# Adding the residual and all sixteen experts' rows in the output tensor by transfers, with expert 1's transposes moved into expert 0's second layer

## The chip, the cores and the metric

The kernel runs on one core of a Trainium2 chip. The metric is device time in microseconds (us) of one execution, the median of several. The engines are TensorE (PE, with its weight loads PEld), VectorE (DVE), ScalarE (ACT), GpSimd (POOL) and SyncE (SP, which here only issues transfers). A "q" behind a name (SPq, POOLq) is that engine's instruction queue.

## The reference, cut to what matters

A cross-attention, a linear attention and a transformer block with a mixture of experts follow each other on 1024 rows of 512 numbers. The change touches the last part alone, the experts and the sum that ends the kernel:

```python
ln2 = _layernorm(hidden_after_attn, ln2_weight, ln2_bias).reshape(-1, H_)
probs = jax.nn.softmax(ln2 @ router_weight.T, axis=-1)
top_p, top_i = jax.lax.top_k(probs, TOP_K)            # 2 of 16 experts for each row
cap = int(np.ceil(T * TOP_K / E * CAP_FACTOR))        # 160 slots for each expert
...
buf = buf.at[exp_idx, pos_c].add(ln2[tok] * keep[:, None].astype(dtype))
h1 = jax.nn.gelu(jnp.einsum('ech,efh->ecf', buf, moe_w1))   # 512 -> 1024
h2 = jnp.einsum('ecf,ehf->ech', h1, moe_w2)                 # 1024 -> 512
out_ent = h2[exp_idx, pos_c] * (gate * keep.astype(dtype))[:, None]
moe_out = jnp.zeros((T, H_), dtype).at[tok].add(out_ent)
return hidden_after_attn + moe_out.reshape(S_, B_, H_)
```

That result is added to the x that entered the block. So each row of the output is x + hidden_after_attn + the weighted rows of its two experts.

## The kernel before, in words

Each engine has a program of its own, written out by hand; semaphores (`s["name"]`) order them, and an engine works strictly in the order of its program. P is 128, D is 512, NT is 8 row tiles, FK is 8 pieces of the hidden width 1024, E is 16, CAP is 160 and REM is 32 (the slots of an expert beyond the first 128).

Up to the router, attention and normalisation leave three things behind: x_all (the x that the block is added to), z3_all (hidden_after_attn) and z5 (the rows normalised for the experts). A DRAM buffer `acc` of 1024 + 160 rows collects the sum: SP writes x_all into it (L362), POOL adds z3_all to it by an accumulating transfer (L1151). Its last 160 rows are a dump for slots that hold no row; SP fills them with zeros early (L351, L352), in the same queue as the zero fill of `dispatched` and the loads of the context tiles.

POOL scatters z5, with the row number and the gates, into the DRAM table `dispatched` by 16 indirect transfers (L1160). SP waits for all of them (L371, L372), then loads expert 1's rows (load_rows, L377 and L378), the tables of row numbers and gates (L383, and L385 four times) and, by way of a DRAM bounce, the slots of expert 15's rows (L387, L389).

Expert 0 doesn't go through `dispatched`: TensorE gathers its rows by one-hot matmuls (hot, L757) into banks 0 to 3, and DVE copies them out with scale and bias (inputs_first, L1613). For the others TensorE transposes the loaded rows (buf_t, L789 and L790; the helper's line is L419) and DVE copies them out (inputs, L1606).

For one expert TensorE does layer1 (L800, eight pieces f of four matmuls in fp32; the output alternates between banks 2 and 3, so piece f waits for the gelu of piece f - 2, semaphore m_act), then layer2: remainder (L809, the last 32 slots) and main_rows (L819 to L821, the first 128 slots, with operands split into a high and a low part, three matmuls for each f). The next expert's buf_t is put between layer1 and layer2, so that DVE's copies run beside layer2. The first two experts are peeled, and there the order is

`layer1(0, 0), layer2(0, 0), buf_t(0, 1), layer1(0, 1), buf_t(1, 0), layer2(0, 1)` (L860).

ACT, for each expert (L1057 to L1087): the high parts of W2 (L1061, the first two ahead, the others in between), for each f the gelu (L1067) and the high part of h1 (L1069), then, once the gates are there (m_gate), the scaled remainder (L1083) and the scaled main rows (L1086, which waits for m_l2, the end of main_rows). Only then come the next expert's weights and gelus.

DVE, for each expert: split (the low parts, L1636 and L1638), the next expert's inputs, gate_of (L1599, which gives m_gate) and outputs (L1624, three additions that finish the remainder). For expert 0, slot_tables (L1580 to L1587, which waits for the tables, meta_in) stands between inputs and gate_of, since the gates come out of it. inputs_first is followed by last_table (L1571 to L1573), and expert 1's part by hot_tables (L1593): both serve expert 15 alone.

POOL, for experts 0 to 14: two indirect transfers that add the remainder's rows (L1172) and the main rows (L1177) to `acc` at the rows named in `tokens`. The transfers of expert e wait until those of e - 1 have landed.

Expert 15 is added another way. Its layer2 does main_rows first and the remainder last; ACT and DVE split both into a high and a low part (L1077, L1656), and TensorE multiplies them by one-hot matrices for the eight row tiles (combine, L846 and L847, 32 matmuls). Meanwhile SP has waited for expert 14's additions and loads `acc` back into x_all (L408, eight transfers); DVE adds each product to it (L1661), and SP stores each tile to the output (L411) and waits for all eight.

## Time and profile before

| what | value |
|---|---|
| runs | 701.25, 701.38, 701.88 us (median 701.38) |
| the profiled execution: its own time | 701.39 us |
| its span, first to last instruction | 699.3 us |
| around the span | 2.09 us |
| PE busy (weight loads beside it) | 657.6 us, 94% (512.3 us, 73%) |
| DVE, ACT, POOL busy | 439.1, 290.2, 102.2 us (63%, 41%, 15%) |
| mean granted TensorE clock, as a share of full speed | 0.978 |

How to read it: a busy engine is no proof of a bound, since the share is a mean over stages with different limits. The rows further down come from the timeline (instructions in order of time, with the idle time of the engine before them and what ended it), the chain that ended last (the work that set the end, followed back), tables of short windows (busy time and granted clock) and the summaries of one source line. A span on POOL is rough: for an indirect transfer the instruction ends before its data have landed.

### The profile page before, as it was taken

Reading aid. Unit: us, or ns where it says so; the run is one execution under the profiler, and the core shown is the slowest. Engines: PE = TensorE matmul, PEld = TensorE weight load, DVE = VectorE, ACT = ScalarE, POOL = GpSimd, SP = SyncE. Lnnn points to the kernel's source line nnn. Section 1 sums busy time; section 2 is a strip of 40 time slices with the busy share of each in tenths; the row PEclk is TensorE's granted clock in tenths of the full one; section 3 lists DMA queues with packets and bytes.
Section 4 is the critical chain, followed back from the end, with each engine's and each line's share of the span. In section 5 each row is a group of like instructions: output and inputs, shape, how many; then the busy total and the mean of one; then the engine's idle time right before and its main releaser. Section 6 shows DMA issues by size and latency. Waiting matters only on the chain.

```text
span 699.3 us, 11481 instructions
## 1 busy us (share of the span) xinstructions
PE 657.6 (94%) x4115; PEld 512.3 (73%) x4115; DVE 439.1 (63%) x1050; ACT 290.2 (41%) x686; POOL 102.2 (15%) x107
## 2 busy tenths in 40 slices
PE   6978999999999999999589888999999999999997
PEld 2725767585776757889468776888888888888885
DVE  0048755656565557758865754867767676767763
ACT  0243422212132236542733433555555555555550
POOL 0022010110201000000101460311111111111110
PEclk9999999999999999999889799999999999999999
DMA  8969945426062400133200796988888888888734
GB/s 295 427 234 388 283 188 202 144 111 231 23 255 66 189 1 1 61 120 123 120 1 1 248 289 152 391 308 293 291 293 288 286 292 284 286 287 282 261 80 179
DMA packets 34089, 144.38 MB, mean 206 GB/s; under 512 B 9749, under 2 KB 11669, under 8 KB 27277
## 3 DMA queue, kind: packets, MB, share of 16 engines
q1 hardware_dynamic: 28860, 132.97, 52.1%
q0 software_dynamic: 5200, 11.03, 7.2%
q8 instruction: 18, 0.29, 0.2%
q14 instruction: 11, 0.08, 0.0%
HBM read 123.16 MB, written 21.05 MB: 206 GB/s over the span
## 4 chain that ended last, share of the span: by engine, by line
PE 61%; issue 27%; DVE 6%; POOL 3%; ACT 2%; DMA 1%; POOLq 0%; DVEq 0%; SPq 0%
PE bank L800 20%; PE bank L819 5%; PE bank L809 4%; PE bank L821 4%; PE bank L820 4%; PE bank L419 3%; PE bank L769 2%; PE bank L428 2%; PE bank L757 1%; PE bank L606 1%; POOL x_all L1123 1%; PE bank L607 1%; PE bank L608 1%; POOL rstd L1105 1%; PE bank L530 1%
## 5 line engine op out<-in xcount | busy, mean ns | idle before, releaser
L800 PE MATMUL bank<-scratch,stream 128*128 128x160 f32 x1024 | 145.0, 303 | 3.9 <-DVE scratch L1606 2.3
L800 PEld LDWEIGHTS bank<-scratch,stream 128*128 128x128 f32 x1024 | 142.5, 192 | 6.7 <-DVE scratch L1606 2.6
L1636 DVE TENSOR_TENSOR w2lo<-stream,w2hi 128x512 fp32r<-128x512 f32 x128 | 87.9, 686 | 38.6 <-ACT w2hi L1061 38.6
L1061 ACT ACTIVATE w2hi<-stream 128x512 fp32r<-128x512 f32 x128 | 77.0, 614 | 0.0
L819 PE MATMUL bank<-w2hi,h1hi 128*128 128x512 f32 x128 | 52.0, 406 | 0.4 <-ACT scratch L1067 0.4
L1638 DVE TENSOR_TENSOR h1lo<-scratch,h1hi 128x128 fp32r<-128x128 f32 x128 | 37.4, 292 | 21.1 <-ACT h1hi L1069 21.0
L1172 POOL DMA_INDIRECT acc<-late,tokens x15 | 20.3, 1354 | 205.8 <-DVE late L1624 205.8
L821 PE MATMUL bank<-w2hi,h1lo 128*128 128x512 f32 x128 | 50.1, 391 | 0.0
L820 PE MATMUL bank<-w2lo,h1hi 128*128 128x512 f32 x128 | 49.8, 389 | 0.0
L874 ACT ACTIVATE stage<-bank 128x512 f32<-128x512 f32 x18 | 10.8, 598 | 86.6 <-PE bank L419 84.4
L1105 POOL TENSOR_TENSOR rstd<-ve,mhalf 128x1 f32<-128x1 f32 x24 | 13.2, 549 | 225.1 <-DVE ve L1195 225.1
L1067 ACT ACTIVATE scratch<-bank 128x160 f32<-128x160 f32 x128 | 37.0, 289 | 16.6 <-PE bank L800 16.6
L530 PE MATMUL bank<-WqkvHi,opThi 128*128 128x512 f32 x96 | 39.4, 410 | 2.8 <-DVE opTlo L1251 2.8
L1624 DVE SCALAR_TENSOR_TENSOR late<-bank,stageB,late 32x512 f32<-32x512 f32 x45 | 33.6, 747 | 12.8 <-ACT late L1083 11.7
L1069 ACT ACTIVATE h1hi<-scratch 128x128 fp32r<-128x128 f32 x128 | 39.6, 310 | 4.1
L1606 DVE TENSOR_SCALAR scratch<-bank,vec 128x128 f32<-128x128 f32 x120 | 33.6, 354 | 8.1 <-PE bank L790 7.6
L532 PE MATMUL bank<-WqkvHi,opTlo 128*128 128x512 f32 x96 | 37.9, 395 | 0.0
L531 PE MATMUL bank<-WqkvLo,opThi 128*128 128x512 f32 x96 | 37.8, 394 | 0.0
L819 PEld LDWEIGHTS bank<-w2hi,h1hi 128*128 128x128 f32 x128 | 24.0, 188 | 17.7 <-issue 12.6
L1086 ACT ACTIVATE late<-bank,stageB 128x512 f32<-128x512 f32 x15 | 10.3, 685 | 56.4 <-PE bank L821 56.4
L460 PE MATMUL bank<-stage,scratch 128*128 128x128 f32 x256 | 32.6, 284 | 0.0
L460 PEld LDWEIGHTS bank<-stage,scratch 128*128 128x128 f32 x256 | 31.4, 201 | 0.5 <-issue 0.5
(243 smaller groups left out, 1222.3 us busy)
## 6 DMA issues: line engine op xcount, KB each, us to landing
stream<-w SPq DMA_DIRECT2D x32, 2048.0 KB, 8.3
stream<-ctx_tr SPq DMA_DIRECT2D x8, 2048.0 KB, 7.7
stream<-ctx_nat SPq DMA_DIRECT2D x8, 2048.0 KB, 7.7
dispatched<-stageB SPq DMA_DIRECT2D x1, 5120.0 KB, 29.1
late<-dispatched SPq DMA_DIRECT2D x15, 256.0 KB
stream<-wqkv SPq DMA_DIRECT2D x1, 3072.0 KB, 22.9
stage<-phi SPq DMA_DIRECT2D x8, 256.0 KB, 7.5
acc<-x_all SPq DMA_DIRECT2D x1, 2048.0 KB, 7.2
```

Of the source, the lines that this page charges most:

```text
L460: last = nc.tensor.matmul(psA0[:, et * P:(et + 1) * P], Mqk[:, k, et * P:(et + 1) * P], z1T[:, k * P:(k + 1) * P], start=(k == 0), stop=(k ...
L530: nc.tensor.matmul(psB[w], hi, WqkvHi[:, k, c], start=(k == 0), stop=False)
L531: nc.tensor.matmul(psB[w], hi, WqkvLo[:, k, c], start=False, stop=False)
L532: last = nc.tensor.matmul(psB[w], lo, WqkvHi[:, k, c], start=False, stop=(k == DK - 1))
L800: last = nc.tensor.matmul(bank[2 + f % 2][:, 0:CAP], W1[q][:, k, f * P:(f + 1) * P], bufT[q][:, k, :], start=(k == 0), stop=(k == DK - 1))
L819: nc.tensor.matmul(out, h1hi[:, f, :], w2hi[:, f, :], start=(f == 0), stop=False)
L820: nc.tensor.matmul(out, h1hi[:, f, :], w2lo[:, f, :], start=False, stop=False)
L821: last = nc.tensor.matmul(out, h1lo[:, f, :], w2hi[:, f, :], start=False, stop=(f == FK - 1))
L1061: nc.scalar.activation(w2hi[:, f, :], W2[q][:, f, :], ACT.Copy).then_inc(s["m_w2hi"], 1)
L1069: nc.scalar.activation(h1hi[:, f, :], h1T[:, f, 0:P], ACT.Copy).then_inc(s["m_h1hi"], 1)
L1636: v.tensor_tensor(w2lo[:, f, :], W2[q][:, f, :], w2hi[:, f, :].bitcast(F32), ALU.subtract).then_inc(s["m_w2lo"], 1)
L1638: v.tensor_tensor(h1lo[:, f, :], h1T[:, f, 0:P], h1hi[:, f, :].bitcast(F32), ALU.subtract).then_inc(s["m_h1lo"], 1)
```

## The change

1. The sum is formed in the output tensor instead of `acc`: x_all is written there, z3_all and the rows of all sixteen experts are added there. Slots without a row get the row number 4095 (formerly one of the dump rows), and the transfers skip numbers above 1023. The two zero fills of the dump rows go.
2. Expert 15 is handled as the others: remainder first, then main_rows, ACT's two scaled copies, DVE's three additions, POOL's two transfers. combine, its split parts, the loads back, the additions on DVE, the eight stores, and expert 15's tables (last_table, hot_tables, the DRAM bounce) go. SP ends with a wait for the last rows.
3. The first piece of layer1 of expert 0 takes its four matmuls in the order in which DVE's copies are ready (2, 3, 0, 1) and waits for each copy alone, instead of for all four.
4. buf_t(0, 1), the transposes of expert 1's rows, stands after the third of the eight pieces of main_rows(0, 0) instead of after the eighth.

The diff, cut to its core:

```diff
-            sp.dma_start(acc[ROWS:ROWS + P, :], zeros).then_inc(s["zeroed"], 16)
-            sp.dma_start(acc[ROWS + P:ROWS + CAP, :], zeros[0:REM, :]).then_inc(s["zeroed"], 16)
...
-            sp.dma_start(acc[0:ROWS, :].rearrange("(r p) d -> p r d", p=P), x_all[:, :, :]).then_inc(s["acc_in"], 16)
+            sp.dma_start(out_dram, x_all[:, :, :]).then_inc(s["acc_in"], 16)
...
-            sp.wait_ge(s["r_tables"], 7)
-            sp.dma_start(last_dram.rearrange("o (p r) -> p (o r)", p=P), last1).then_inc(s["last_in"], 16)
-            sp.wait_ge(s["last_in"], 16)
-            sp.dma_start(last_slots, last_dram.broadcast_to([P, ROWS])).then_inc(s["last_in"], 16)
...
+            sp.wait_ge(s["acc_in"], 16)
             sp.wait_ge(s["rows_out0"], 32 * (E // 2))
-            sp.wait_ge(s["rows_out1"], 32 * (E // 2 - 1))
-            for r in range(NT):
-                sp.dma_start(x_all[:, r, :], acc[r * P:r * P + P, :]).then_inc(s[f"acc_back{r // 4}"], 16)
-            for r in range(NT):
-                sp.wait_ge(s["g_out"], r + 1)
-                sp.dma_start(out_dram[:, r, :], x_all[:, r, :]).then_inc(s["stored"], 16)
-            sp.wait_ge(s["stored"], 16 * NT)
+            sp.wait_ge(s["rows_out1"], 32 * (E // 2))
...
-            def layer1(i, q):
+            def layer1(i, q, first=False):
                 e = i * 2 + q
-                wait(pe, "m_bufe", e + 1)
+                if not first:
+                    wait(pe, "m_bufe", e + 1)
...
-                    for k in range(DK):
+                    order = (2, 3, 0, 1) if first and f == 0 else range(DK)
+                    for k in order:
+                        if first and f == 0 and k != order[-1]:
+                            pe.wait_ge(s["r_hot"], NT + order.index(k) + 1)
+                        elif first and f == 0:
+                            pe.wait_ge(s["m_bufe"], 1)
...
-            def main_rows(i, q):
+            def main_rows(i, q, pieces=range(FK)):
...
-            layer1(0, 0), layer2(0, 0), buf_t(0, 1), layer1(0, 1), buf_t(1, 0), layer2(0, 1)
+            layer1(0, 0, first=True)
+            pe.wait_ge(s["m_act"], FK)
+            pe.wait_ge(s["w2_in0"], 16)
+            remainder(0, 0), main_rows(0, 0, range(3)), buf_t(0, 1), main_rows(0, 0, range(3, FK))
+            layer1(0, 1), buf_t(1, 0), layer2(0, 1)
...
-            layer1(i, 0), buf_t(i, 1), layer2(i, 0), layer1(i, 1), layer2(i, 1, last=True)
-            combine(0, 0), combine(0, 1), combine(0, 2)
-            for r in range(NT):
-                combine(1, r)
-                r + 3 < NT and combine(0, r + 3)
+            layer1(i, 0), buf_t(i, 1), layer2(i, 0), layer1(i, 1), layer2(i, 1)
...
-                if last:
-                    wait(act, "scattered", 16 * NT * TOPK)
-                    for part, done in enumerate(("m_l2", "m_rem")):
-                        wait(act, done, e + 1)
-                        nc.scalar.activation(last_hi[part][:, :], bank[5 + 2 * part][:, :], ACT.Copy,
-                                             scale=gate_now[q][:, part:part + 1]).then_inc(s["f_hi"], 1)
-                    return
...
-            pool.dma_start(acc[0:ROWS, :].rearrange("(r p) d -> p r d", p=P), z3_all, accum_op=ALU.add).then_inc(s["acc_sum"], 16)
-            pool.wait_ge(s["zeroed"], 64)
+            pool.dma_start(out_dram, z3_all, accum_op=ALU.add).then_inc(s["acc_sum"], 16)
+            pool.wait_ge(s["zeroed"], 32)
...
-            for e in range(E - 1):
+            for e in range(E):
...
-                    out=acc, out_offset=bass.IndirectOffsetOnAxis(ap=tokens[0][:, e:e + 1], axis=0),
-                    in_=rows_out[q][:, 0, :], in_offset=None, compute_op=ALU.add,
+                    out=out_rows, out_offset=bass.IndirectOffsetOnAxis(ap=tokens[0][:, e:e + 1], axis=0),
+                    in_=rows_out[q][:, 0, :], in_offset=None, bounds_check=ROWS - 1, oob_is_err=False, compute_op=ALU.add,
...
-                    v.tensor_scalar(spare[:, i, :], meta[i][:, :, 0], 0.0, dump[i], ALU.is_equal, ALU.mult)
+                    v.tensor_scalar(spare[:, i, :], meta[i][:, :, 0], 0.0, float(NO_SLOT), ALU.is_equal, ALU.mult)
...
-                for k in range(DK):
+                for k in (2, 3, 0, 1):
                     last = v.tensor_scalar(bufT[0][:, k, :], bank[k][:, 0:CAP], vec[:, V_W2 + k:V_W2 + k + 1],
                                            vec[:, V_B2 + k:V_B2 + k + 1], ALU.mult, ALU.add)
-                last.then_inc(s["m_bufe"], 1)
+                    last.then_inc(s["m_bufe" if k == 1 else "r_hot"], 1)
...
-            inputs_first(), last_table()
+            inputs_first()
...
-            hot_tables()
...
-            split(i, 0), inputs(E - 1, 1), gate_of(E - 2, 0), outputs(i, 0), split(i, 1), gate_of(E - 1, 1)
-            for part in range(2):
-                dve.wait_ge(s["f_hi"], part + 1)
-                v.scalar_tensor_tensor(out=last_lo[part][:, :], in0=bank[5 + 2 * part][:, :], scalar=gate_now[1][:, part:part + 1],
-                                       in1=last_hi[part][:, :].bitcast(F32), op0=ALU.mult, op1=ALU.subtract).then_inc(s["f_lo"], 1)
-            for r in range(NT):
-                dve.wait_ge(s[f"acc_back{r // 4}"], 64)
-                dve.wait_ge(s["c_sum"], r + 1)
-                v.tensor_tensor(x_all[:, r, :], bank[LAST_BANK[r]][:, :], x_all[:, r, :], ALU.add).then_inc(s["g_out"], 1)
+            split(i, 0), inputs(E - 1, 1), gate_of(E - 2, 0), outputs(i, 0), split(i, 1), gate_of(E - 1, 1), outputs(i, 1)
```

## Rows read from the trace of the kernel before

**Rows 1.** Chain that ended last, in order of time: start us, us, what.

```profile
451.35 8.79 PE bank L800 x64
...
670.96 8.81 PE bank L800 x64
```

**Rows 2.** Timeline of the end: start, us, engine, line [idle before, releaser].

```profile
663.34 1.92 PE L809 MATMUL bank<-stream,scratch 128*32 128x512 f32 x16
...
670.57 0.39 PE L821 MATMUL bank<-w2hi,h1lo 128*128 128x512 f32 x1
...
671.00 0.69 ACT L1086 ACTIVATE late<-bank,stageB 128x512 f32<-128x512 f32 x1 [4.06 <-PE bank L821]
...
671.96 1.54 POOL L1177 DMA_INDIRECT acc<-late,tokens  x1 [0.59 <-ACT late L1086]
...
676.87 3.66 SPq L408 DMA_DIRECT2D x_all<-acc  x8
...
680.15 0.50 PE L819 MATMUL bank<-w2hi,h1hi 128*128 128x512 f32 x1 [0.40 <-ACT scratch L1067]
```

**Rows 3.** The same timeline: the eight stores of the output.

```profile
690.92 6.08 SPq L411 DMA_DIRECT2D out<-x_all  x8
```

**Rows 4.** Timeline of the first two experts, TensorE and SP.

```profile
412.73 8.96 PE L800 MATMUL bank<-scratch,stream 128*128 128x160 f32 x64 [1.59 <-DVE scratch L1613]
...
423.94 0.50 PE L819 MATMUL bank<-w2hi,h1hi 128*128 128x512 f32 x1
...
424.35 0.73 SPq L378 DMA_DIRECT2D late<-dispatched  x1
...
425.61 3.06 SPq L385 DMA_DIRECT2D stageB<-dispatched  x4
...
426.11 0.39 PE L819 MATMUL bank<-w2hi,h1hi 128*128 128x512 f32 x1
...
429.55 0.60 PE L419 MATMUL bank<-cst,late 128*128 128x128 f32 x4
...
432.58 10.67 PE L800 MATMUL bank<-scratch,stream 128*128 128x160 f32 x64 [2.33 <-DVE scratch L1606]
```

**Rows 5.** Timeline of the same stretch, VectorE and ScalarE.

```profile
430.29 2.24 DVE L1606 TENSOR_SCALAR scratch<-bank,vec 128x128 f32<-128x128 f32 x8 [7.59 <-PE bank L790]
...
432.45 0.37 DVE L1580 TENSOR_SCALAR stageB<-stageB,cst 128x16 f32<-128x16 f32 x2
...
433.94 0.68 ACT L1083 ACTIVATE late<-bank,stageB 32x512 f32<-32x512 f32 x1 [11.57 <-DVE stageB L1599]
...
436.14 0.28 ACT L1067 ACTIVATE scratch<-bank 128x160 f32<-128x160 f32 x1
```

**Rows 6.** Windows: stretch, length, PE busy (count), granted clock, DMA share, GB/s.

```profile
411.40:412.20 0.80, 0.00 (x0) 1.00 1.10 343
...
432.40:432.80 0.40, 0.21 (x1) 0.50 0.75 184
...
435.60:436.00 0.40, 0.40 (x4) 0.77 0.66 183
```

**Rows 7.** The summary of line L385 (tables), its transfers from issue to landing.

```profile
DMA to landing us min/median/max: 2.3/2.7/3.0
```

**Rows 8.** Timeline after expert 1's additions, VectorE: hot_tables and what follows.

```profile
449.71 2.30 DVE L1593 TENSOR_SCALAR hot_last<-wloop,cst 128x1024 fp32r<-128x1024 f32 x2
452.62 0.69 DVE L1636 TENSOR_TENSOR w2lo<-stream,w2hi 128x512 fp32r<-128x512 f32 x1 [0.62 <-ACT w2hi L1061]
```

**Rows 9.** The summary of line L66, the program's end: count, duration ns, starts us.

```profile
L66 POOLq DRAIN  x1: 7097/7097/7097, 671.7 to 671.7; - x1
...
L66 SPq DRAIN  x1: 13/13/13, 699.1 to 699.1; - x1
```

**Rows 10.** The summary of line L1177, its transfers from issue to landing.

```profile
DMA to landing us min/median/max: 4.9/8.6/10.3
```

**Rows 11.** The page's DMA issues: POOL's scatter with a bounds check.

```profile
dispatched<-qbuf,scat POOLq DMA_INDIRECT x16, 13.2
```

More of the change, by code:

```diff
@@ L56 @@
 C_TOK = C_IOTA + CAP
-C_DUMP, C_LAST = C_TOK + NT, C_TOK + NT + 2
-C_END = C_LAST + 2
+C_END = C_TOK + NT
 KW = P + HG
@@ L134, in build @@
         WprojLo = over("WprojLo", "late", 4096, [REP, D])
-        hot_last = [over(f"hot_last{i}", "late", 4096 + i * ROWS, [ROWS]) for i in range(2)]
-        last_slots = wloop[:, 4096:4096 + ROWS]
         bufT = [scratch[:, 640 * q:640 * q + 640].rearrange("p (k c) -> p k c", k=DK) for q in range(2)]
@@ L159, in build @@
         z5 = z5w[:, :, 0:D]
-        last_hi = [over(f"last_hi{i}", "qbuf", 2 * i * D, [D]) for i in range(2)]
-        last_lo = [over(f"last_lo{i}", "qbuf", (2 * i + 1) * D, [D]) for i in range(2)]
         h1lo = over("h1lo", "WoutHi_place", 0, [FK, P])
@@ L201, in build @@
         token1 = cst[:, C_TOK:C_TOK + NT]
-        dump = [cst[:, C_DUMP + i:C_DUMP + i + 1] for i in range(2)]
-        last_slot = [cst[:, C_LAST + i:C_LAST + i + 1] for i in range(2)]
         def small(name, n, dt=F32):
@@ L224, in build @@
         top8, idxf = table(3, 0, 64), table(3, 64, 16)
-        topp, pos, slot, keep, t16, slotf, keep_last = (table(3, 256 + 16 * i, 16) for i in range(7))
-        last1 = table(3, 432, 8)
+        topp, pos, slot, keep, t16, slotf = (table(3, 256 + 16 * i, 16) for i in range(6))
         meta = [table(0, 64 * i, 64).rearrange("p (e c) -> p e c", e=E) for i in range(2)]
@@ L810, in remainder @@
                 last.then_inc(s["m_rem"], 1)
-            def main_rows(i, q):
+            def main_rows(i, q, pieces=range(FK)):
                 e = i * 2 + q
-                wait(pe, "m_main", e - 1)
-                for f in range(FK):
+                if 0 in pieces:
+                    wait(pe, "m_main", e - 1)
+                for f in pieces:
                     wait(pe, "m_h1lo", e * FK + (f + 1))
@@ L821, in main_rows, with layer2 @@
                     last = nc.tensor.matmul(out, h1lo[:, f, :], w2hi[:, f, :], start=False, stop=(f == FK - 1))
-                last.then_inc(s["m_l2"], 1)
-            def layer2(i, q, last=False):
+                if FK - 1 in pieces:
+                    last.then_inc(s["m_l2"], 1)
+            def layer2(i, q):
                 wait(pe, "m_act", (i * 2 + q) * FK + FK)
                 wait(pe, f"w2_in{q}", i * 16 + 16)
-                if last:
-                    main_rows(i, q), remainder(i, q)
-                else:
-                    remainder(i, q), main_rows(i, q)
-            def combine(part, r):
-                out = bank[LAST_BANK[r]][:, :]
-                if part == 0:
-                    if r == 0:
-                        pe.wait_ge(s["m_hot"], 2)
-                        pe.wait_ge(s["f_lo"], 1)
-                        pe.wait_ge(s["m_main"], E - 1)
-                        pe.wait_ge(s["m_t2e"], E - 1)
-                    if r == NT - 1:
-                        pe.wait_ge(s["f_lo"], 2)
-                elif r == 0:
-                    pe.wait_ge(s["f_lo"], 2)
-                hot = hot_last[part][:, r * P:r * P + P]
-                nc.tensor.matmul(out, hot, last_hi[part][:, :], start=(part == 0), stop=False)
-                last = nc.tensor.matmul(out, hot, last_lo[part][:, :], start=False, stop=(part == 1))
-                if part:
-                    last.then_inc(s["c_sum"], 1)
+                remainder(i, q), main_rows(i, q)
             def pair(i):
@@ L1055, in _, with expert @@
                     nc.scalar.activation(pexp[:, c], lsh[:, c], ACT.Exp).then_inc(s["d_exp"], 1)
-            def expert(i, q, last=False):
+            def expert(i, q):
                 e = i * 2 + q
@@ L1091, in _ @@
                 expert(i, 0), expert(i, 1)
-            expert(E // 2 - 1, 0), expert(E // 2 - 1, 1, last=True)
+            expert(E // 2 - 1, 0), expert(E // 2 - 1, 1)
         @block_.gpsimd
@@ L1587, in slot_tables @@
                 link(v.tensor_tensor(gates.rearrange("p e w -> p w e"), chosen, gate1, ALU.add))
-            def hot_tables():
-                dve.wait_ge(s["last_in"], 32)
-                for i in range(2):
-                    v.tensor_scalar(hot_last[i][:, :].rearrange("p (r t) -> p r t", r=NT), last_slots.rearrange("p (t r) -> p r t", r=NT),
-                                    last_slot[i], None, ALU.is_equal).then_inc(s["m_hot"], 1)
             def gate_of(e, q):
```

21 lines of the change are left out of this document (5 added, 16 removed).

## The prediction

> **What bounds the kernel now.** I read the chain that ended last first. From expert 2 on it holds TensorE's instructions and nothing else: layer1 of expert 2 begins at 451.35, that of expert 15 at 670.96, thirteen experts of 16.89 us each [rows 1]. The reader is to see that this stretch has no waits, so an edit there is worth nothing, and what is won before 451.35 arrives at the end in full. That leaves two places: the two peeled experts, where TensorE stops, and what follows expert 15's layer1, where the last transfer sets the end.
>
> At the front I read TensorE's timeline and then ScalarE's. TensorE stops twice, 1.59 us before expert 0's layer1 (for DVE's four copies) and 2.33 us before expert 1's (for DVE's eight copies of the transposed rows) [rows 4]. Expert 1's layer1 then takes 10.67 us where one takes 8.79 [rows 1, 4]. Two things lie in that excess: the granted clock is 0.50, the lower of its two levels (1.2 GHz instead of 2.4), from about 432.4 to 435.8 [rows 6], and ScalarE hands back the first gelu only at 436.14 + 0.28 = 436.42, before which piece 2 can't start [rows 5]. From there six pieces of 8.79 / 8 = 1.10 us end at 443.0, and the layer's row ends at 432.58 + 10.67 = 443.25. So at the end of this layer it is ScalarE's lateness that counts. ScalarE was late because its L1083 waited for the gates until 433.94, and the gates came from VectorE's tables, begun at 432.45 behind its copies [rows 5].
>
> At the end I read the timeline and the rows of the program's end: layer2 from 680.15, the first store at 690.92, eight stores, the end of the span at 699.3 [rows 2, 3].
>
> **The front, step by step.** Order of piece 0: the fourth copy still ends where it did, but three of the four matmuls are done by then. 32 matmuls take 8.96, one 0.28; the gain is 0.84 [rows 4], so main_rows begins at 423.94 - 0.84 = 423.10. Three pieces take 426.11 - 423.94 = 2.17, and TensorE comes to the transposes at 425.27.
>
> There it must wait for expert 1's rows, a wait the trace of before does not show: SP issues them from 424.35, once POOL's scatters have landed, which the change doesn't move. They landed by 429.55 at the latest, where the transposes run without a wait [rows 4], and hardly before 424.35 + 2.3 = 426.65 (the quickest of the next transfers [rows 7]). I take 2.7 (their median) and a little for the longer issue: 427.2. So TensorE stops 1.9 us (1.4 to 4.3), with the five last pieces of main_rows queued behind. Transposes 430.29 - 429.55 = 0.74, five pieces 429.55 - 426.11 = 3.44: layer1 of expert 1 begins at 431.4 instead of 432.58, with no wait for VectorE, whose 2.24 of copies lie beside the five pieces. Two pieces end at 433.6.
>
> VectorE's copies end at 427.2 + 0.74 + 2.24 = 430.2. Then come the tables, which wait for their own transfers: these are issued until 425.61 + 3.06 = 428.67 and take 2.3 to 3.0 [rows 4, 7]. Counted from the last issue's begin (3.06 / 4 = 0.77 earlier) or from its end, the last lands between 430.2 and 431.7; I take 430.9. From the tables' begin to L1083 it was 433.94 - 432.45 = 1.49, so L1083 runs at 432.39; the first gelu 436.14 - 433.94 = 2.20 later ends at 434.87. Main_rows is over by then, so ScalarE's L1086 doesn't wait. Piece 2 starts at 434.87 instead of 436.42. **The front gives 1.55 us**, between 0.75 (tables at 431.7) and 2.2 (tables at 430.2). Most of what is cleared on TensorE is thus not cashed: the next late thing is the gates.
>
> **The end, step by step.** All other experts do remainder, then main rows: 670.57 - 663.34 = 7.23 from the first matmul to the last. Expert 15's last now starts at 680.15 + 7.23 = 687.38; ScalarE's copy follows after 671.00 - 670.57 = 0.43, at 687.81; POOL's transfer after 671.96 - 671.00 = 0.96, at 688.77 [rows 2]. The remainder's copy, VectorE's three additions and POOL's first transfer lie beside main_rows, as for expert 14. The landing of expert 14's last rows was seen by SP 676.87 - 671.96 = 4.91 after that, when no weights were loading: 693.7. But the program ends only when every engine has drained, and POOL's drain, entered behind that same transfer, ended at 671.7 + 7.1 = 678.8, 6.84 after the transfer's begin and 1.9 after the landing [rows 9]. Before, this was long over when the stores came; now it is last: 688.77 + 6.84 = 695.6. From SP's own drain to the end of the span it is 0.2 [rows 9]: 695.8. **The end gives 3.5 us** (699.3 - 695.8).
>
> The Trainium skill (DMA: Bandwidth & Descriptors, Anatomy of one DMA — SWDGE path) fits a POOL transfer as 2.0 us plus its bytes at 436 GB/s, an estimate of 2.6 us for these 256 KB. By it the landing would come 2.3 sooner, and with POOL's drain as far behind it as before the time would be 694.0; the row has 4.91, and I keep the row.
>
> **What costs nothing.** Skipped row numbers: at least 2560 - 2048 = 512 of the slots are empty, so the transfers get smaller, and the loop hides them as before. SP's bounce for expert 15's slots stood behind the tables' loads; without it the loads for expert 2 leave earlier, and they are not needed before 451.35. last_table is three short operations on VectorE, which next waits for the first gelu. hot_tables' 2.30 end about when ScalarE's weights arrive, for which VectorE waits another 0.62 [rows 8]. If that cover were gone, removing them would be a further gain of at most 2.3. Writing x and z3 to the output instead of `acc` moves the same bytes at the same places. The zero fills stood ahead of a context tile in SP's queue, of which TensorE had no need yet; nothing but a gain could come of it.
>
> **The sum.** 699.3 - 1.55 - 3.5 = 694.25, plus 2.09 around the span (701.39 - 699.3): **696.3 us**. The profiled execution's 701.39 stands at the median of the runs, 701.38.
>
> **Rivals.** *The landing alone ends it.* POOL's drain might have waited on something of that moment. Then the span ends 0.2 after 693.7, and the time is 694.4. For it: no row names what the drain waits for. Against: it outlasted the instruction's own 1.54 by 5.3 us on an otherwise idle POOL. Chance 0.17.
>
> *The moved transposes only move the stop.* The stop inside main_rows may cost the clock as the 2.33 one did; the 1.59 one at 411 did not [rows 4, 6], and 1.9 lies between. At the lower level for as long as there, 3.4 us, TensorE loses 1.7: layer1 of expert 1 begins at 433.1, pieces 0 and 1 end at 435.3, and the front keeps 1.1. If the rows land at 429.55 as well, layer1 begins at 433.7 at full clock and 435.4 at half, the two pieces end at 437.6, and the front loses 1.2: 701.39 - 3.5 + 1.2 = 699.1. The middle is a front worth nothing: 697.9. Chance 0.13.
>
> *The last rows land late, and it is slower.* The only other transfers with a bounds check, POOL's scatters, took 13.2 [rows 11], and additions under weight loads up to 10.3 [rows 10]. Each microsecond beyond 4.9 is one at the end, with the drain behind it: from 10.0 on nothing is won, from 11.4 it is slower by more than 0.2%, at 13.2 the time is 704.6. Against: the scatters stood sixteen in a queue beside weight loads, and at the end nothing else moves. Chance 0.05. The Trainium skill (DMA: Bandwidth & Descriptors, Issuing engine by pattern) says that transfers from Sync are generally faster than GpSimd's, a rule against this exchange; here it is one POOL transfer against a chain of loads, matmuls, additions and eight stores.
>
> **How the numbers follow.** The forecast has 0.60, the rivals 0.17, 0.13 and 0.05, and 0.05 is left for a gain eaten by something unnamed, with a time within 0.2% (1.4 us, about what a measurement of this kernel can tell from no change). Faster: 0.60 + 0.17 + 0.13 = 0.90; same 0.05; slower 0.05. The range reaches down to the landing alone with a front of 2.1 (693.9) and up to a front that loses 0.7 (698.6).
>
> **What would show it.** Right: TensorE idle some 1.9 us before L419 near 425; no wait before expert 1's layer1; L1083 near 432.4, begun when the tables have landed; each later expert's layer1 about 1.5 earlier; POOL's last transfer near 687.2; POOL's drain last, some 6.8 after it; the span about 694.2. Wrong: a drain that ends with the landing, a granted clock of 0.50 in main_rows of expert 0, the last rows landing later than 6 us after issue, or any wait in the loop of experts 2 to 13.

## The result, and the profile after

| | before | after |
|---|---|---|
| time, median of 13 runs each (lowest to highest) | 702.89 us (701.25 to 704.92) | 699.6 us (696.84 to 700.45) |
| ratio after / before, 95% interval | | 0.9948 (0.9935 to 0.9961) |
| profiled execution: own time; span | 701.39; 699.3 | 699.65; 697.8 |

The change gains 0.5%, where 0.72% (5.05 us) was forecast, and the 699.6 lies 1.0 us above the range. The 13 runs of before, its first three among them, have a median 1.5 us above that of those three alone.

I cut both traces at the same instructions: G, the start of the gather's second half (the x32 group on TensorE, whose code is the same in both); X2 and X15, where layer1 of experts 2 and 15 starts on TensorE's timeline; and the end of the span.

| us | start to G | G to expert 0's layer1 | G to X2 | X2 to X15 | X15 to end | span |
|---|---|---|---|---|---|---|
| before | 406.52 | 6.21 | 44.67 | 219.61 | 28.50 | 699.3 |
| after | 408.29 | 5.25 | 44.33 | 219.62 | 25.56 | 697.8 |

So the span's -1.5 is +1.77 ahead of G, where nothing that TensorE does was changed, -0.34 in the front and -2.94 at the end. The loop between has not moved by more than 0.01.

The front, first on TensorE's timeline of the changed kernel (start, us, engine, line, operation; in brackets the idle time before it and what ended it):

```profile
413.54 0.67 PE L785 MATMUL bank<-scratch,stream 128*128 128x160 f32 x3 [0.63 <-DVE scratch L1558]
...
429.82 0.66 PE L398 MATMUL bank<-cst,late 128*128 128x128 f32 x4 [2.59 <-DMA late<-dispatched]
...
430.34 0.59 PE L805 MATMUL bank<-w2hi,h1hi 128*128 128x512 f32 x1
...
435.46 1.79 PE L785 MATMUL bank<-scratch,stream 128*128 128x160 f32 x12
```

The order of piece 0 did what it says: 0.63 of idle time instead of 1.59 [rows 4], and main_rows begins 0.82 sooner after G (16.60 instead of 17.42; 0.84 was forecast). The 2.33 ahead of expert 1's layer1 are gone, and 2.59 stand ahead of the transposes instead. The five pieces that follow them run at the lower level of the clock (1.2 GHz), as the windows of the same trace show (stretch, length, busy time and count of PE, PEld, DVE, ACT, POOL, then the granted clock, DMA share, GB/s):

```profile
428.29:430.29 2.00, 0.47 (x4) 0.47 (x5) 0.00 (x0) 0.00 (x0) 0.00 (x0) 1.00 0.70 44
430.29:432.29 2.00, 2.00 (x8) 1.61 (x7) 1.66 (x7) 0.00 (x0) 0.00 (x0) 0.57 0.56 23
432.29:434.29 2.00, 2.00 (x6) 1.56 (x6) 0.88 (x7) 0.00 (x0) 0.00 (x0) 0.58 0.94 222
434.29:436.29 2.00, 2.00 (x13) 1.77 (x12) 1.15 (x8) 0.92 (x2) 0.00 (x0) 1.00 0.75 278
```

Beside that, the chain of the gates, on the timelines of SP, VectorE and ScalarE:

```profile
425.91 0.33 SPq L365 DMA_DIRECT2D late<-dispatched  x1
426.28 0.72 SPq L366 DMA_DIRECT2D late<-dispatched  x1
427.05 0.43 SPq L371 DMA_DIRECT2D stageB<-dispatched  x1
427.53 3.56 SPq L373 DMA_DIRECT2D stageB<-dispatched  x4
...
430.63 2.24 DVE L1551 TENSOR_SCALAR scratch<-bank,vec 128x128 f32<-128x128 f32 x8 [6.97 <-PE bank L769]
433.98 0.26 DVE L1532 TENSOR_SCALAR stageB<-stageB 128x16 f32<-128x16 f32 x2 [1.12 <-DMA stageB<-dispatched]
...
435.37 0.68 ACT L1041 ACTIVATE late<-bank,stageB 32x512 f32<-32x512 f32 x1 [12.04 <-DVE stageB L1544]
435.96 0.66 ACT L1044 ACTIVATE late<-bank,stageB 128x512 f32<-128x512 f32 x1
436.53 1.14 ACT L1026 ACTIVATE w2hi<-stream 128x512 fp32r<-128x512 f32 x2
437.57 0.28 ACT L1032 ACTIVATE scratch<-bank 128x160 f32<-128x160 f32 x1
```

The reader is to see two things that end together. TensorE's pieces 0 and 1 take 2.33 (as in the later profile of this kernel) from 435.46, to 437.8. ScalarE's first gelu is through at 437.85; it comes behind L1041, which waited for the gates. These wait 1.12 for the tables, where VectorE did not have to wait before [rows 5].

The end, the timeline and then the rows of the program's end (count, duration in ns, starts in us):

```profile
689.24 0.69 ACT L1044 ACTIVATE late<-bank,stageB 128x512 f32<-128x512 f32 x1 [4.84 <-PE bank L807]
690.70 1.54 POOL L1135 DMA_INDIRECT out<-late,tokens  x1 [1.77 <-ACT late L1044]
```

```profile
L65 POOLq DRAIN  x1: 7129/7129/7129, 690.5 to 690.5; - x1
L65 SPq COMPARE_BRANCH  x1: 38/38/38, 695.6 to 695.6; - x1
```

The eight stores [rows 3] are gone. SP sees the last rows landed at 695.6, 4.9 after POOL's start, and POOL's drain ends 2.0 after that and is last. But POOL starts 1.46 after ScalarE's copy begins; in before it was 0.96 [rows 2].

### The profile page after: what moved, and what is told of

Read it like the earlier page. It is cut to its first block, busy times and chain, and to the rows that moved or that the text cites. A ratio compares the mean times of both kernels' runs of the same rounds, so it can differ in the third digit from the quotient of the medians.

```text
span 697.8 us, 11411 instructions
## 1 busy us (share of the span) xinstructions
PE 650.4 (93%) x4083; PEld 505.8 (72%) x4083; DVE 431.6 (62%) x1038; ACT 290.1 (42%) x686; POOL 110.7 (16%) x109
## 4 chain that ended last, share of the span: by engine, by line
PE 55%; issue 28%; DVE 6%; POOL 4%; ACT 2%; DMA 2%; SPq 1%; POOLq 0%; DVEq 0%
PE bank L785 19%; PE bank L805 4%; PE bank L794 4%; PE bank L807 4%; PE bank L806 4%; PE bank L748 2%; PE bank L398 2%; PE bank L407 2%; PE bank L585 1%; POOL x_all L1081 1%; PE bank L586 1%; PE bank L587 1%; DMA dispatched<-qbuf,scat 1%; POOL rstd L1063 1%; POOL dispatched L1118 1%
## 5 line engine op out<-in xcount | busy, mean ns | idle before, releaser
L1130 POOL DMA_INDIRECT out<-late,tokens x16 | 21.8, 1360 | 206.0 <-DVE late L1569 206.0
L839 ACT ACTIVATE stage<-bank 128x512 f32<-128x512 f32 x18 | 10.8, 598 | 88.2 <-PE bank L398 85.9
L1569 DVE SCALAR_TENSOR_TENSOR late<-bank,stageB,late 32x512 f32<-32x512 f32 x48 | 35.9, 747 | 15.0 <-ACT late L1041 13.8
L1135 POOL DMA_INDIRECT out<-late,tokens x16 | 30.2, 1885 | 15.5 <-ACT late L1044 15.2
L1041 ACT ACTIVATE late<-bank,stageB 32x512 f32<-32x512 f32 x16 | 10.9, 679 | 52.3 <-DVE stageB L1544 50.5
```

## Experiments

All were timed in five rounds against the kernel before on the same chip, in four groups (e1 to e4, e5 to e8, e9 to e12, e13 to e15), each on a chip of its own. "Gate" is the start of the first expert's remainder copy on ScalarE (L1041 above), "gelu" expert 1's first; all are us after G in one profile each.

| run | gate | gelu | X2 | X15 to end | median us | ratio to before (95%) |
|---|---|---|---|---|---|---|
| before | 27.42 | 29.62 | 44.67 | 28.50 | | |
| after | 27.08 | 29.28 | 44.33 | 25.56 | 699.6 | 0.9948 (0.9935-0.9961) |
| e1_end | 27.31 | 29.51 | 44.55 | 25.56 | 699.78 | 0.9965 (0.9954-0.9977) |
| e2_front | 27.25 | 29.45 | 44.52 | 28.49 | 702.67 | 1.0000 (0.9989-1.0011) |
| e3_tables_act | 32.14 | 34.33 | 51.77 | 25.57 | 705.79 | 1.0050 (1.0037-1.0063) |
| e4_bound | 27.49 | 29.68 | 44.73 | 25.12 | 699.51 | 0.9958 (0.9945-0.9971) |
| e5_rows_act | 26.59 | 29.48 | 44.55 | 25.60 | 700.28 | 0.9953 (0.9935-0.9971) |
| e6_late | 26.29 | 28.48 | 45.21 | 25.55 | 699.95 | 0.9967 (0.9940-0.9993) |
| e7_tables_held | 26.23 | 29.34 | 44.40 | 25.56 | 698.59 | 0.9938 (0.9918-0.9957) |
| e8_late_held | 26.89 | 29.09 | 44.13 | 25.55 | 699.1 | 0.9935 (0.9918-0.9952) |
| e9_one_table | 25.73 | 28.85 | 43.94 | 25.64 | 698.04 | 0.9930 (0.9908-0.9951) |
| e10_split | 25.94 | 28.13 | 43.17 | 25.14 | 698.44 | 0.9930 (0.9907-0.9954) |
| e11_split_gates | 24.37 | 29.07 | 46.39 | 25.02 | 700.04 | 0.9964 (0.9945-0.9983) |
| e12_tail16 | 27.19 | 29.38 | 44.43 | 24.18 | 697.64 | 0.9931 (0.9904-0.9959) |
| e13_piece | 26.83 | 29.02 | 44.10 | 25.56 | 699.12 | 0.9959 (0.9944-0.9975) |
| e14_after | 27.39 | 29.59 | 44.64 | 25.62 | 699.68 | 0.9953 (0.9938-0.9968) |
| e15_split | 25.81 | 28.00 | 43.05 | 25.10 | 697.03 | 0.9928 (0.9915-0.9940) |

**Which part carries the gain.** e1_end is the changed kernel with the order of piece 0 and the place of the transposes as before; e2_front is the kernel before with those two edits alone.

```diff
 e1_end, in inputs_first and then on TensorE:
-for k in (2, 3, 0, 1):
+for k in range(DK):
-remainder(0, 0), main_rows(0, 0, range(3)), buf_t(0, 1), main_rows(0, 0, range(3, FK))
-layer1(0, 1), buf_t(1, 0), layer2(0, 1)
+layer1(0, 0), layer2(0, 0), buf_t(0, 1), layer1(0, 1), buf_t(1, 0), layer2(0, 1)
```

> The changed kernel with its front undone: pieces of layer1 in the old order behind one wait, the transposes of expert 1 after the whole of expert 0's second layer, as before. The sum in the output tensor and the end by transfers stay. If the end carries the gain (28.34 us from expert 15's layer1 to the end of the span before, 25.4 in the changed kernel's trace), the ratio to the kernel before is 0.9958 (-2.9 us), and the front of the trace shows the old stops of 1.6 and 2.3 us. If the gain comes from the front, the ratio is near 1. The last transfer of POOL should begin about 1.5 us after ScalarE's last copy, with the drain ending some 7 us after that.

> The kernel before with only the two edits at the front (order of piece 0, transposes after the third piece of main rows). If the front is worth what one pair of traces shows (44.83 against 44.49 us from the second half of the gather to expert 2's layer1), the ratio is 0.9995 (-0.3 us). If my prediction's term of 1.55 us was right and the trace of the changed kernel is an unlucky one, 0.9978. By the rival that the stop in main rows and the lower clock cost more than they bring: above 1.

The end alone gives 0.35%, the front alone nothing that can be measured (1.0000, within 0.11%). In the traces the end is 25.56 in e1_end, the same as in after, and the front of e2_front reaches X2 0.15 sooner than before.

**The end.** e4_bound puts the bound of the transfers into a register once, ahead of the loop; e12_tail16 lets the very last transfer carry 16 rows and leaves out the other 112 of expert 15.

```diff
 e4_bound:
+bound = pool.to_reg(ROWS - 1)
-bounds_check=ROWS - 1
+bounds_check=bound
 e12_tail16, the last expert only:
-ap=tokens[0][:, e:e + 1] ... in_=rows_out[q][:, 0, :]
+ap=tokens[0][0:16, e:e + 1] ... in_=rows_out[q][0:16, 0, :]
```

> The changed kernel with the bound of POOL's transfers put into a register once ahead of the loop, so that no register move stands between the wait and the transfer. If the move, and with it a wait on an instruction of its own, is what made POOL's last transfer begin 1.46 us after ScalarE's last copy began instead of 0.96, it begins near 0.96 again and the time falls by 0.5 us (ratio 0.994 instead of 0.9948). If the bounds check itself costs it, nothing changes.

> The changed kernel whose very last transfer adds 16 rows instead of 128 (the other 112 rows of expert 15 are not added). Theory (GpSimd's drain ends some 2 us after the last transfer has landed): the 16 rows land in less than 4.9 us, the drain lasts 4.5 to 6.5 us instead of 7.13, and the end comes 23.0 to 25.0 us after expert 15's layer 1 starts instead of 25.56; ratio to before 0.991 to 0.9945. Rival (the drain lasts 7.1 us from the transfer's dispatch whatever it carries): 25.3 to 25.7 us, ratio 0.9945 to 0.9965.

The summary of the transfers' line says where the half microsecond went: in after, each of the sixteen has a register move in POOL's queue, which carries the wait; in e4_bound there is none, and the last transfer starts 0.97 after ScalarE's copy. After, then e4_bound's timeline:

```profile
L1135 POOLq MOVE  x16: 29/29/29, 439.1 to 690.0; - x16
L1135 POOL DMA_INDIRECT out<-late,tokens x16: 1541/1880/2312, 441.5 to 690.7; - x16
```

```profile
689.51 0.69 ACT L1044 ACTIVATE late<-bank,stageB 128x512 f32<-128x512 f32 x1 [4.87 <-PE bank L807]
690.48 1.54 POOL L1136 DMA_INDIRECT out<-late,tokens  x1 [1.38 <-ACT late L1044]
```

The end is 0.44 shorter for it, too little for the times of whole runs to tell (0.9958 against 0.9948, overlapping intervals). In e12_tail16 the drain shrank with the landing; POOL's start on the timeline, then the rows of the program's end:

```profile
690.44 1.30 POOL L1136 DMA_INDIRECT out<-late,tokens  x1 [1.83 <-ACT late L1044]
```

```profile
L65 POOLq DRAIN  x1: 5606/5606/5606, 690.2 to 690.2; - x1
...
L65 SPq COMPARE_BRANCH  x1: 38/38/38, 693.4 to 693.4; - x1
```

Landing 3.0 after the start instead of 4.9, drain 5.61 instead of 7.13, ending 2.4 after the landing: the drain is not of a fixed length, and it ends 2.0 to 2.4 after the landing in both. The landing and the number of rows moved together here, so which of the two it goes by is not shown.

**The front: the tables' landing.** I first took ScalarE's idle queue for a way to issue the tables sooner (e3); then held back SP's next loads (e7).

```diff
 e3_tables_act, behind expert 0's last gelu:
-sp.dma_start(meta[0], ...), sp.dma_start(meta[1][j...], ...)  x4
+act.dma_start(meta[0], ...), act.dma_start(meta[1][j...], ...)  x4
 e7_tables_held: the same, and ahead of the loads for expert 2
+sp.wait_ge(s["meta_in"], 16 * (1 + P // REM))
```

> The changed kernel with the five transfers of the tables issued by ScalarE, which is idle then, instead of by SP behind expert 1's rows. Theory 'tables': the gates alone hold back expert 1's gelus, so they come about 1.5 us earlier and the ratio falls from 0.9948 to about 0.993. Theory 'both': TensorE itself reaches piece 2 of expert 1's layer1 only 0.15 us before the gelu is there, because of its stop and the lower clock, so the gates come earlier but the ratio stays within 0.0005 of the changed kernel's, 0.9948.

> The changed kernel with the slot tables issued by ScalarE's queue, as in the run that was slower, but SyncE now waits for the tables to land before it issues expert 2's rows and weights. Theory (that run was slower because expert 2's rows and 2 MB of weights shared the DMA engines with the tables): the tables land within 3.5 us of their last issue, about 5 us earlier than there and 2 to 3 us earlier than in the changed kernel, the stop of 4.51 us in expert 1's layer 1 is gone, expert 2's layer 1 starts 44.0 to 44.4 us after the gather's second half (TensorE's stop for the rows is now the only limit), ratio 0.994 to 0.9965. Rival (ScalarE's queue itself is slow with tables of 16-byte pieces): they land 9 us after issue all the same, 50 us or more, ratio 1.003 to 1.007.

Both theories for e3 fell: it was slower. Its last table was issued by 428.1 and landed at 437.6, and TensorE stopped 4.51 in expert 1's layer1:

```profile
437.60 0.26 DVE L1535 TENSOR_SCALAR stageB<-stageB 128x16 f32<-128x16 f32 x2 [5.29 <-DMA stageB<-dispatched]
```

The DMA issues of e3 and then of e7 (operation, count, KB each, median us to landing):

```profile
stageB<-dispatched ACTq DMA_DIRECT2D x4, 8.0 KB, 9.2
```

```profile
stageB<-dispatched ACTq DMA_DIRECT2D x4, 8.0 KB, 2.4
```

With expert 2's rows and 2 MB of weights held back, the same queue lands them in 2.4. So SP's queue order had protected the tables: what stood behind them could not start until they were issued. The Trainium skill (DMA: Bandwidth & Descriptors, Issuing engines are not separate DMA queues) says that transfers of all issuing engines interleave on the same 16 DMA engines, and that a second issuer saves only issue time, "usually small relative to the DMA itself". The first half agrees with 9.2 against 2.4. The second agrees for most tables taken singly: in after, three of the four small ones take 0.49 to issue, the fourth 1.97, and they land in 2.8 (median). But seven transfers stand in one queue, and SP issues them for 5.2 us (425.91 to 431.09).

e7 itself came out at 44.40: the gate was 0.85 sooner than in after (0.60 of it because SP's first issue came sooner, see below), the rows were still awaited for 2.95, and ScalarE's main copy then waited 0.81 for TensorE's slow main_rows.

**Which of the two limits.** e6 moves the transposes behind piece 5, e8 has this and e7 together, e13 puts them back behind all pieces, e9 leaves out three of the four copies of the small table, so that three of four partial sums of the remainder have no gates of their own.

```diff
 e6_late, e8_late_held:
-main_rows(0, 0, range(3)), buf_t(0, 1), main_rows(0, 0, range(3, FK))
+main_rows(0, 0, range(6)), buf_t(0, 1), main_rows(0, 0, range(6, FK))
 e13_piece:
+main_rows(0, 0, range(8)), buf_t(0, 1), main_rows(0, 0, range(8, FK))
 e9_one_table:
-for j in range(P // REM):
+for j in range(1):
-dve.wait_ge(s["meta_in"], 16 * (1 + P // REM))
+dve.wait_ge(s["meta_in"], 32)
```

> The changed kernel with expert 1's transposes after piece 5 of expert 0's main rows instead of after piece 2; nothing else. Theory (two limits coincide in the changed kernel: TensorE's own stop for the rows, 2.59 us, and the landing of the slot tables, on which the first gelu of expert 1 waits): the stop for the rows shrinks below 0.5 us and layer 1 of expert 1 starts 1 to 2 us earlier than the 27.2 us after the gather's second half that it had, but its piece 2 still waits for the tables, so expert 2's layer 1 starts 44.3 (44.1 to 44.5) us after the gather's second half, and the time is that of the changed kernel, ratio to before 0.9948 to 0.9965. Rival (the transposes' wait and the half clock behind it are the only limit): 42.9 to 43.7 us, ratio 0.992 to 0.994.

> Both edits: the transposes after piece 5, and the tables from ScalarE's queue with SyncE holding back expert 2's loads until they have landed. Theory (two coinciding limits): only with both gone does expert 2's layer 1 move, to 42.3 to 43.6 us after the gather's second half (44.33 in the changed kernel), ratio 0.9925 to 0.9945. Rival (something else, such as the weights of expert 2 that leave later, sets the next stop): 44 us or more, ratio 0.995 or more.

> The changed kernel with one of the four copies of the remainder's table (three of the four L373 transfers left out: the gates of three of the four partial sums of each expert's remaining rows are whatever lies in the table's place). Theory (in the changed kernel ScalarE's chain from the first gate on, two scaled copies, two weight copies, gelu, sets when expert 2 starts: 17.25 us after L1041's start in its trace; and L1041 waits for the landing of the last table): the tables land before VectorE has expert 1's inputs done, L1041 starts about 26.0 us after the gather's second half instead of 27.08, the first gelu 28.3 instead of 29.28, expert 2's layer 1 43.2 to 43.6 instead of 44.33; ratio to before 0.9925 to 0.995. Rival (TensorE's stop and its half clock behind the moved transposes set it): 44.1 to 44.4, ratio 0.9945 to 0.9965.

> The changed kernel with expert 1's transposes back behind all of expert 0's main rows (as in the kernel before); the order of expert 0's first piece and the end stay changed. Theory (the path runs through the landing of the dispatch's scatters, SyncE's issue of rows and tables, the landing of the tables, the gate and ScalarE's chain to the first gelu; TensorE's 0.96 us from the piece order leads only to a later wait): no stop for the rows, TensorE at full clock, VectorE done with expert 1's inputs about 25.0 us after the gather's second half (25.94 in the run with the end alone, less 0.96), the tables landed at 25.0 to 25.7, so L1041 at 26.4 to 27.1 and expert 2's layer 1 at 43.6 to 44.4: the moved transposes were worth at most 0.1 us, perhaps less than nothing. Ratio to before 0.9935 to 0.9965. Rival (the moved transposes carried the front's gain): 45 us or more, ratio 0.9965 or more.

Read the table by rows: from the gelu to X2 it is 15.04 to 15.09 in every run but e3, e6 and e11 (44.33 - 29.28 = 15.05 in after). In all of these X2 follows ScalarE's first gelu of expert 1 by the same time. And the gelu comes 2.2 behind the gate, unless TensorE is late itself (e9: ScalarE's main copy waited 0.81 for main_rows, so X2 came to 43.94, not to the 43.2 to 43.6 expected). So with earlier tables alone 0.39 of after's 44.33 goes, and then TensorE's stop and clock are the limit.

e8 missed what was expected of both edits together, 42.3 to 43.6: it came to 44.13. VectorE waits for no table there, but its copies of expert 1's inputs stand ahead of the tables, and they wait for the rows. These landed 22.55 after G, later than the 21.53 of after (4.76 after SP's first issue instead of 3.91).

e13 answers what the moved transposes are worth: without them X2 comes at 44.10, and with them at 44.33 to 44.73 in five profiles (after, e2, e4, e12, e14). So they bring nothing that can be seen, and may cost some tenths; the times of the runs can't tell (0.9959 against 0.9953 for e14). The clock falls to the lower level in e13 as well (0.50 from 432 to 434), but in layer1, where ScalarE is the slower one anyway.

e6 was the miss that taught most. Its gate came 0.8 sooner (0.55 of it because SP's first issue came sooner) and its X2 0.9 later: the stop lay in layer1, and the clock fell behind the gelu. e6's timeline and windows, then e8's timeline, where the same stop was 1.33:

```profile
430.98 2.44 PE L785 MATMUL bank<-scratch,stream 128*128 128x160 f32 x16 [0.94 <-DVE scratch L1551]
435.64 8.46 PE L785 MATMUL bank<-scratch,stream 128*128 128x160 f32 x48 [2.22 <-ACT scratch L1032]
```

```profile
433.00:436.00 3.00, 0.78 (x6) 0.53 (x5) 2.18 (x4) 2.85 (x7) 0.00 (x0) 1.00 0.94 313
436.00:439.00 3.00, 3.00 (x14) 3.00 (x13) 2.97 (x8) 2.61 (x7) 1.86 (x1) 0.53 1.02 434
439.00:442.00 3.00, 3.00 (x22) 3.00 (x21) 1.62 (x5) 2.14 (x7) 1.57 (x1) 0.91 1.02 437
```

```profile
437.33 6.79 PE L782 MATMUL bank<-scratch,stream 128*128 128x160 f32 x48 [1.33 <-ACT scratch L1029]
```

Six pieces take 8.46 instead of 6.79: 1.67 at the lower level, which is also the excess of e6's 16.73 from gelu to X2.

**A version built on that.** e5 shares the issuing between two queues by rows and tables, e10 (and e15, the same kernel again beside the changed one) more evenly, with e4's bound, e6's place and e7's holding back; e11 also builds the gates ahead of expert 1's inputs.

```diff
 e5_rows_act:
-load_rows(1, 1)
+act.dma_start(rows_in[1][:, 0, :], ...), act.dma_start(rows_in[1][:, 1, 0:P], ...)
 e10_split, e15_split, beside the edits of e4 and e6:
-load_rows(1, 1)
+act.dma_start(rows_in[1][:, 0, :], ...), sp.dma_start(rows_in[1][:, 1, 0:P], ...)
-for j in range(P // REM):
+for j in range(2):
     sp.dma_start(meta[1][j * REM:j * REM + REM], ...)
+for j in range(2, P // REM):
+    act.dma_start(meta[1][j * REM:j * REM + REM], ...)
+sp.wait_ge(s["meta_in"], 16 * (1 + P // REM))
 e11_split_gates: the same, and on VectorE
-split(0, 0), inputs(1, 1), slot_tables(), gate_of(0, 0), outputs(0, 0)
+split(0, 0), slot_tables(), gate_of(0, 0), inputs(1, 1), outputs(0, 0)
```

> The changed kernel with expert 1's two row transfers issued by ScalarE's queue, so that the tables are first in SyncE's queue; nothing held back. Theory: rows and tables are issued together, the tables some 0.7 us earlier than before and still ahead of expert 2's loads in their own queue; rows and tables share the engines and each lands a little later for it; expert 2's layer 1 starts 43.7 to 44.4 us after the gather's second half, ratio 0.994 to 0.996. Rival (any second queue spoils the tables' landing, as ScalarE's tables showed): tables land later than 3.5 us after their issue, 45 us or more, ratio over 0.996.

> The changed kernel with the bound in a register, the transposes after piece 5, and the five table and two row transfers shared between SyncE's and ScalarE's queues (each issues some 2.5 us instead of 4.9), SyncE holding expert 2's loads back until the tables have landed. Theory (ScalarE's chain from the gate on): VectorE's order (expert 1's inputs, then the tables) now sets the gate; L1041 starts 26.0 to 26.5 us after the gather's second half, expert 2's layer 1 17.2 later at 43.2 to 43.8; from expert 15's layer 1 to the end 25.1 us; ratio 0.9915 to 0.994. Rival (two queues only lengthen the landing, as with the rows at 4.4 us in the run with the tables held): 44.1 us or more, ratio 0.9935 or more.

> The same, and VectorE builds the tables and the first gate before expert 1's inputs. Theory (ScalarE's chain): L1041 starts 24.8 to 25.3 us after the gather's second half, but layer 1 of expert 1 now starts only at about 27.2, behind a stop of TensorE of up to 4 us; if the granted clock stays at 1.00 in the layer, the first gelu is at 28.3 and expert 2's layer 1 at 43.2 to 43.6; ratio 0.9915 to 0.994. Rival (the stop lowers the clock in the layer, as it did in the run with the late transposes alone, 0.50 to 0.83 for 6 us): 44.2 to 45.3 us, ratio 0.9935 to 0.9955.

> The changed kernel itself, beside the two others of this call. Theory: the stop for the rows (2.59 us), the half clock behind it, the wait for the tables (1.12) and the transfer 1.46 us behind ScalarE's last copy repeat within 0.3 us; expert 2's layer 1 44.2 to 44.5 us after the gather's second half, the end 25.5 to 25.6 after expert 15's layer 1; ratio 0.9935 to 0.9965. Rival (the stage times of the first profile were one execution's accident): the stop or the table wait differs by more than 0.5 us.

> The kernel with the bound in a register, the late transposes and the transfers shared between two queues once more, timed beside the changed kernel. Theory: 43.2 us after the gather's second half and 25.1 for the end again, so 1.2 + 0.4 = 1.6 us (0.23%) below the changed kernel of the same call; ratio 0.9915 to 0.9945. Rival (the 1.2 us lower median of its first run was the spread between calls): within 0.5 us of the changed kernel.

ScalarE waits for the scatters ahead of its transfers, as SP does (left out of the cut). e5 bought little, 44.55 where 43.7 to 44.4 was expected: its rows landed no sooner (a stop of 3.08, and the slow main_rows behind it). e11's gate came first of all, at 24.37, but TensorE stopped 3.08 ahead of expert 1's layer1, and the whole layer took 11.91 with the clock at 0.50 for 6 us: 46.39, beyond what its rival expected. e10 and e15 keep every stop at 1.33 or less, the six pieces take 6.79 again, and X2 comes at 43.17 and 43.05. e15's timeline:

```profile
427.60 0.66 PE L400 MATMUL bank<-cst,late 128*128 128x128 f32 x4 [0.45 <-DMA late<-dispatched]
...
430.70 2.44 PE L787 MATMUL bank<-scratch,stream 128*128 128x160 f32 x16 [0.95 <-DVE scratch L1561]
434.47 6.79 PE L787 MATMUL bank<-scratch,stream 128*128 128x160 f32 x48 [1.33 <-ACT scratch L1034]
```

On the same chip it took 697.03 beside 699.68 for the changed kernel: ratios to before of 0.9928 and 0.9953, so 0.25%, or 1.8 us by the ratios, where 1.6 was expected and the profiles say 1.59 + 0.52. The intervals touch (0.9940 and 0.9938); it is the best version here by a margin about as large as what can be told. e14_after repeats the stop (2.73), the slow main_rows and the wait for the tables (1.30), with X2 at 44.64, 0.14 later than expected.

Not all of that is the sharing. SP's first issue waits for POOL's scatters, and it doesn't stand at one place after G: at 17.0 to 17.2 in e1, e3, e5, e6, e7, e10, e11 and e15, at 17.5 to 17.8 in the others (17.62 in after, 17.57 in e14, 17.46 in before). The first scatter starts 10.8 to 10.9 ahead of G in the first of these groups (and in before) and 10.3 ahead of it in the others, before any instruction that e10 moves; why is not settled. Counted from SP's first issue, X2 comes after 26.0 to 26.1 in e10 and e15 and after 26.7 to 27.2 in the five profiles with the changed kernel's front. So of the 1.16 (e10 against after) and 1.59 (e15 against e14) some 0.4 and 0.6 had come before the first shared transfer was issued.

## Why the prediction was wrong

**The front (forecast 1.55, bounds 0.75 to 2.2).** This step failed, in two of its terms: the landing of the tables, and the five pieces counted at full clock. The front measured 0.34 in the first profile and 0.03 in the second, and e2_front gained nothing. Less G's shift of 1.77, the trace can be laid beside the sum. TensorE came to the transposes at 425.46 (425.27 forecast): right. The rows landed at 428.05 (427.2, inside the bounds), 3.54 after the second row transfer was issued, where the sum took 2.85. Layer1 of expert 1 began at 433.69 (431.4), since the five pieces took 5.12 at the lower level instead of 3.44. The tables began at 432.21 (430.9, bounds 430.2 to 431.7): they were issued 0.15 later, the four issues took 3.56 instead of the 3.06 of before, and the last landed 2.9 after its issue, not 2.2. Either term alone was enough to spoil the sum: TensorE's first two pieces ended at 436.0 and the gelu at 436.1, where 434.87 was forecast and before had 436.42. Naming the gates as the next late thing was right; only, they were late by nearly all that was to be gained. In before VectorE's copies ended about when the tables were in (in e13, where they end 0.80 sooner after G, they wait 0.23), so its row could not show that the tables were a limit of their own. And the 0.82 that piece 0 gives TensorE leads to a longer wait for the rows, because SP's issue of rows and tables hangs on the scatters. Without the moved transposes some of it does arrive: 0.57 in e13 (44.10 against 44.67).

**The rival that came true** is the moved stop with the lower clock and a front worth nothing, 697.9 in before's frame. It had a chance of 0.13 because I took a stop of 1.9 to be undecided between 1.59 and 2.33; it became 2.59. The clock alone is not the whole of it: e8 has neither the long stop nor the low clock, nor a wait for tables, and still gains only 0.2 over after, because VectorE does expert 1's inputs ahead of the tables and the rows for them landed late. In e10 and e15, with the rows in at 21.59 and 21.46 after G (in part because SP's first issue came sooner), X2 moves.

**The end (forecast 3.5).** 2.94. The mechanism was right: the drain is last, 2.0 behind the landing, the landing 4.9 behind the start, and e12 shows that the drain has no fixed length. The size was off by the register move (POOL's start 1.46 after ScalarE's copy instead of 0.96; e4 takes 0.49 of that away), and by under 0.1 between the rows. The rival of a landing that ends the program alone is out, the slower one too: the last rows landed in 4.9.

By the Trainium skill's estimate (DMA: Bandwidth & Descriptors, Anatomy of one DMA — SWDGE path) the landing would have come 2.6 after the start and the end 2.3 sooner. The rows have 4.9 for 256 KB and 3.0 for 32 KB, which is 1.9 us for the difference of 229 KB, some 120 GB/s where the page has 436; for these additions to scattered rows the row was the better price.

**What costs nothing** held: the loop is the same to 0.01, and TensorE waits nowhere in it.

**The frame.** The sum stood against one execution of 701.39 that seemed to be the median. Thirteen runs gave 702.89. The missed terms (1.21 in the front, 0.56 at the end) put the forecast at 698.1; the other 1.5 up to 699.6 are about this. One term that the sum carried over changed too, to the good: the time around the span, 2.09 in the sum, is 2.06 in the mean of the runs of before (2.04 in e2) and 1.82 in those of the changed kernel (1.82 in e1), so it goes with the end. Of the 5.05 that was forecast, the profiles show 3.28 from G on and these 0.24; the two ratios of the changed kernel say 3.7 and 3.3. So the times give no sign of a loss ahead of G.

## What to carry to other kernels

When an edit clears a wait, list the other inputs of the instruction that comes next in order of their arrival: a second one that was ready just in time is a limit that the trace of before cannot show, and its price is the gain itself. Before spreading transfers over two queues, ask what stands behind them in the first one, since the queue's order may be all that keeps bulk loads from running beside small, urgent ones. A stop costs more than its length when the clock falls behind it in work that sets the pace: put it where another engine is slower anyway, or split it.

## What the runs showed of the hardware

- A bound given as a number costs one register move per transfer on POOL, which takes over the wait: 0.5 us from ScalarE's copy to the transfer (1.46 against 0.96 to 0.97).
- POOL's drain at the program's end ended 2.0 us after its last transfer had landed with 128 rows (7.13 long, after) and 2.4 with 16 (5.61 long, e12).
- TensorE's granted clock stayed at 1.00 behind stops of 1.33 and 1.53 (e8) and fell to 0.50, the lower level, behind stops of 2.22 to 3.08 (e6, e13, after, e11). In before it was 1.00 behind 1.59 and 0.50 behind 2.33 [rows 4, 6]. No stop between 1.59 and 2.22 was seen.
- G lies between 405.63 and 410.03 over the profiles. Part of it is the clock early on: the same sixteen matmuls took 5.35 in after, where the granted clock was 0.50 from 46 to 48, and 3.65 in e13_piece, where it was 1.00. After, then e13_piece:

```profile
44.65 5.35 PE L463 MATMUL bank<-stream,stage 128*64 128x512 f32 x16 [0.73 <-issue]
```

```profile
44.75 3.65 PE L463 MATMUL bank<-stream,stage 128*64 128x512 f32 x16 [0.73 <-issue]
```

Why this differs from one profile to the next is not settled here; it is as large as most effects of this study, so stages were compared from G on.
